# The front stages of a state-space phase packed into earlier slots, and its relu moved from ScalarE to VectorE

## The chip, the cores and the metric

The kernel runs on one core of one Trainium2 chip. The metric is the device time in microseconds (us) of one execution, lower is better. The engines of a core are TensorE (PE in the profile; PEld its weight loads), VectorE (DVE), ScalarE (ACT), GpSimd (POOL) and SyncE (SP), which here only issues transfers.

## What is computed

A decoder of two layers over 64 sequences of 128 tokens with 128 channels. Its first block, the only one that the diff touches, is a state-space layer with 16 states per channel:

```python
h = _norm(x, (1, 2)) @ w_in.T + b_in
h0 = h
hc = conv1d(h, conv_w, width 3) + conv_b
h = silu(_norm(hc, (2,)))
Bm = h @ w_B.T + b_B
Cm = h @ w_C.T + b_C
Delta = softplus((h @ w_d1.T + b_d1) @ w_d2.T + b_d2)
A_bar = exp(-Delta[..., None] * exp(A_log))
BX = (Delta * h)[..., None] * Bm[:, :, None, :]
# scan over the tokens: state = A_bar * state + BX
y = einsum('blfn,bln->blf', states, Cm) + D * h
out = _norm(y * silu(h0), (2,)) @ w_out.T + b_out + x0
x = _layernorm(x + out)
```

The later blocks (attention, cross attention, feed-forward, twice) follow phase by phase.

## The kernel before

`ssm_phase` keeps channels on the partitions and works on groups of NB = 4 sequences, so a tile is 128x512 in float32 and there are G = 16 groups. The work on a group has three parts.

The **front** makes what the scans need: the norm, `h`, the convolution, its norm, silu (through exponentials and logarithms only, so that one table of functions serves), the gate, one matmul for B and C (`pv`, 96 rows, three copies of the same 32) and one for the delta before its softplus (`pf`). Softplus is made as relu(z) + log(1 + exp(-|z|)): ScalarE writes |z| (step `absz`, L409), `ez`, `lz` and `relu` (L415), and GpSimd adds. For the matmuls that spread a row of C over all partitions, `bc3` holds B and C as three bfloat16 parts: `hi` (ScalarE, L406), `mid` (ScalarE, L417) and `lo` (GpSimd, L238), from the float32 copy `bcf` (step `bc`, L403). The rows of B in `bcf` go to DRAM (`rows`) and come back spread over the partitions into `bcopy`.

The **main** part is 16 slots, one per state. For state j: ScalarE makes `decay` = exp(a_j * delta) in PSUM (L447), GpSimd makes `bx` = bcopy * drive_u (L256), TensorE spreads the row of C into `pc[j % 2]` (L288), VectorE scans (L523) and multiplies with pc into `prod` (L529), TensorE adds the product into `py` (L276, matmul with the identity, two passes in float32).

The **tail** takes `py`, adds D * h (`y`, L503), gates, centres, normalises (`norm`, L507), multiplies with w_out (`out`, L337 and L338, four passes), and makes the last layer norm (`var2` L343, `ln2` L433, `rstd2` L435, L512 into `xo`).

Each engine has one program, written out by hand as `step(g, p, front, main, tail)` with 16 slots k. In slot k of step g TensorE makes pc for state k-1 and the y sum for state k-4, VectorE scan and product for state k-2, ScalarE decay k, GpSimd bx k. Behind this come the tail of group g-1, stage k, and then the front of group g+1, stage k+2 (`LEAD` = 2; front stages 0 and 1 of group g+2 fall in slots 14 and 15). `front_pe`, `front_act`, `front_dve`, `front_pool` and `tail_*` hold the stages. A step of a `Track` is a semaphore count: `step("x")` marks it, `at("x", g)` is what another engine waits for. Every engine takes its instructions in the order written. The buffers `f1`, `f2`, `f3`, `bcf`, `pf`, `pv` and `pt` exist once.

`drive` runs step -1 (front only), 0 to 15, and 16 (tail only); a front runs beside a main part in steps 0 to 14. Background transfers of weights and context for later phases are issued by ScalarE in slots 2 and 4 of the first 14 groups. The next phase begins when all engines have left this one.

Of the kernel before, what the change touches and what calls it, by code (L numbers as in the profile page):

```python
# [82 lines left out]
def ssm_phase(nc, S, W):  # L83
# [8 lines left out]
    with ExitStack() as ctx:  # L92
# [27 lines left out]
        rest = sb("rest", [96, N])  # L120
# [23 lines left out]
        vf = tr("vf", "sum sub ssum csum csub cssum clip")  # L144
        sf = tr("sf", "sq lnv rstd h conv csq clnv crstd e1 ln1 sg1 e2 ln2 sg2 bc hi absz ez lz relu mid")
# [34 lines left out]
        with nc.Block() as block:  # L180
            @block.sync
            def _(sp):
# [7 lines left out]
                def step(g, p, front, main, tail):  # L190
                    q = 1 - p
                    for k in range(SLOTS):
# [10 lines left out]
                        if front and k == 12:  # L203
                            sp.wait_ge(*sf.at("bc", g + 1))
                            sp.dma_start(S["rows"][q], bcf[0:STATES, :]).then_inc(stored_b, 16)
# [13 lines left out]
            def _(pool):  # L219
# [3 lines left out]
                def front_pool(k, g, q):  # L223
                    if k == 11:
                        pool.wait_ge(*sf.at("crstd", g))
                        gp.tensor_tensor(b4(zc[:]), b4(f1[:]), over(small[:, 7, :]), ALU.mult).then_inc(*gf.step("cz"))
                    if k == 12:
                        pool.wait_ge(*sf.at("sg1", g))
                        gp.tensor_tensor(hs[:, q, :], zc[:], f1[:], ALU.mult).then_inc(*gf.step("silu"))
                    if k == 13:  # L230
                        pool.wait_ge(*sf.at("sg2", g))
                        gp.tensor_tensor(b4(gate[:, q, :]), h0, b4(sig[:]), ALU.mult).then_inc(*gf.step("gate"))
                    if k == 14:
                        pool.wait_ge(*sf.at("hi", g))
                        gp.tensor_tensor(rest[:], bcf[:], bc3[:, q, :], ALU.subtract).then_inc(*gf.step("r1"))
                    if k == 16:
                        pool.wait_ge(*sf.at("mid", g))
                        gp.tensor_tensor(bc3[0:32, q, :], rest[0:32, :], bc3[0:32, q, :],  # L238
                                         ALU.subtract).then_inc(*gf.step("lo"))
                        gp.tensor_tensor(delta[:, q, :], f2[:], f3[:], ALU.add).then_inc(*gf.step("delta"))  # L240
                    if k == 17:
# [25 lines left out]
            def _(pe):  # L267
# [11 lines left out]
                def step(g, p, front, main, tail):  # L279
                    q = 1 - p  # L280
                    for k in range(SLOTS):
                        if u := unit(g, p, k, 1, main, tail):
                            gu, pu, j, r = u
                            if j == 0:
                                pe.wait_ge(*gf.at("lo", gu))
# [9 lines left out]
                def front_pe(k, g, q):  # L295
                    if k == 0:
                        pe.wait_ge(*vf.at("sum", g))
                        if begun(g - 1):
                            pe.wait_ge(*sf.at("relu", g - 1))
# [9 lines left out]
                    if k == 6:  # L309
                        pe.wait_ge(*sf.at("h", g))  # L310
                        mm(b4(pf[:]), W["conv"][:, 0, :], hpad[:, :, 0:SEQ], start=True, stop=False)
                    if k == 7:
                        for t in (1, 2):
                            op = mm(b4(pf[:]), W["conv"][:, t, :], hpad[:, :, t:t + SEQ], start=False, stop=t == 2)
# [10 lines left out]
                def tail_pe(k, g, q):  # L325
# [5 lines left out]
                    if k == 7:  # L331
# [1841 lines left out]
```

## Time and profile before

| | |
|---|---|
| median of 3 runs | 3474.93 us (3472.97 to 3476.51) |
| profiled execution, its own time | 3474.93 us |
| its span, first to last instruction | 3473.2 us |
| busy TensorE, VectorE, ScalarE, GpSimd | 3122.7, 1767.0, 1993.0, 1151.4 us |
| mean granted clock of TensorE | 0.953 |
| the edited phase | from 9 us to about 656 us |

Start times count from the first instruction of the span. A line such as L523 is a line of the kernel before. "[0.74 <-PE a_py L276]" behind an instruction says that its engine stood idle for 0.74 us ahead of it and that TensorE's L276 released it. "<-" between names reads as output from inputs, a leading `a_` marks tiles of this phase, and buffer numbers are left out.

### The profile page before, as it was taken

Reading aid. Unit: us, or ns where it says so; the run is one execution under the profiler, and the core shown is the slowest. Engines: PE = TensorE matmul, PEld = TensorE weight load, DVE = VectorE, ACT = ScalarE, POOL = GpSimd, SP = SyncE. Lnnn points to the kernel's source line nnn. Section 1 sums busy time; section 2 is a strip of 40 time slices with the busy share of each in tenths; the row PEclk is TensorE's granted clock in tenths of the full one; section 3 lists DMA queues with packets and bytes.
Section 4 is the critical chain, followed back from the end, with each engine's and each line's share of the span. In section 5 each row is a group of like instructions: output and inputs, shape, how many; then the busy total and the mean of one; then the engine's idle time right before and its main releaser. Section 6 shows DMA issues by size and latency. Waiting matters only on the chain. (4 is left out here: it accounts for less than half of the span.)

```text
span 3473.2 us, 44194 instructions
## 1 busy us (share of the span) xinstructions
PE 3122.7 (90%) x12438; PEld 1669.8 (48%) x12438; DVE 1767.0 (51%) x2623; ACT 1993.0 (57%) x3736; POOL 1151.4 (33%) x954
## 2 busy tenths in 40 slices
PE   5888888799999999957679999999998879999999
PEld 2333333477777777722234444444444634444443
DVE  5999999455555555589934333333333311111110
ACT  4676676266666666545657777777775523333333
POOL 4778778222222222256623333333332000000000
PEclk8999999799999999988889999999999979999999
DMA  3545544100000000011100000000001300000000
GB/s 99 165 141 159 159 140 141 47 18 22 16 22 18 20 22 16 14 45 48 42 22 14 14 18 14 14 14 14 14 17 43 124 27 19 21 21 21 18 18 15
DMA packets 104264, 159.17 MB, mean 46 GB/s; under 512 B 11904, under 2 KB 44560, under 8 KB 104208
## 3 DMA queue, kind: packets, MB, share of 16 engines
q1 hardware_dynamic: 97872, 144.89, 12.4%
q10 hardware_dynamic: 6336, 13.60, 1.3%
q8 instruction: 26, 0.43, 0.1%
q14 instruction: 30, 0.25, 0.0%
HBM read 85.77 MB, written 4.72 MB: 26 GB/s over the span
## 5 line engine op out<-in xcount | busy, mean ns | idle before, releaser
L1355 POOL TENSOR_TENSOR d_pr<-d_pr,d_keep 128x512 f32<-128x512 f32 x256 | 320.4, 1273 | 566.7 <-ACT d_pr L1513 566.7
L770 POOL TENSOR_TENSOR b_pn<-b_e,b_inv 128x616 f32<-128x616 f32 x128 | 161.3, 1260 | 605.4 <-DVE b_inv L951 605.4
L256 POOL TENSOR_TENSOR a_bx<-a_bcopy,a_drive_u 128x512 f32<-128x512 f32 x256 | 319.9, 1270 | 17.2 <-DVE a_state L523 11.9
L523 DVE TENSOR_TENSOR_SCAN a_state<-a_decay,a_bx 128x512 f32<-128x512 f32 x256 | 311.2, 1215 | 2.4 <-POOL a_bx L256 1.9
L276 PE MATMUL a_py<-a_prod,consts 128*128 128x512 f32 x512 | 293.2, 657 | 2.3 <-DVE a_t L503 1.2
L1908 PE MATMUL f_ph<-f_hb,wb 128*128 128x512 f32 x512 | 232.8, 599 | 6.3 <-ACT f_hb L1943 6.3
L447 ACT ACTIVATE a_decay<-a_delta,neg_a 128x508 f32<-128x508 f32 x256 | 174.1, 682 | 102.1 <-DVE a_state L523 101.9
L1908 PE MATMUL f_ph<-f_ha,wb 128*128 128x512 f32 x512 | 229.0, 596 | 2.3 <-DVE f_ha L1972 2.3
L926 DVE TENSOR_REDUCE b_peak<-b_pscore 128x8 f32<-128x616 f32 x128 | 102.3, 799 | 216.4 <-PE b_pscore L807 216.4
L876 ACT ACTIVATE b_yy<-b_py,y_bias 128x154 f32<-128x154 f32 x512 | 169.4, 382 | 67.6 <-PE b_py L816 67.5
L1577 DVE TENSOR_SCALAR d_ln<-d_pn 128x512 f32<-128x512 f32 (+1 forms) x160 | 101.8, 636 | 197.5 <-PE d_pn L1408 197.5
L816 PE MATMUL b_py<-b_cf,wb 128*128 128x154 f32 x1024 | 192.2, 311 | 8.9 <-ACT b_yy L876 4.6
L1408 PE MATMUL d_pn<-d_sq,consts 128*128 128x512 f32 (+1 forms) x320 | 168.8, 610 | 19.4 <-ACT d_sq L1476 18.9
L288 PE MATMUL a_pc<-a_bc,sel 96*128 96x512 bf16 x256 | 107.5, 420 | 85.1 <-DVE a_prod L529 83.7
L529 DVE TENSOR_TENSOR a_prod<-a_state,a_pc 128x512 f32<-128x512 f32 x256 | 175.9, 687 | 14.8 <-DVE a_state L523 2.8
L816 PEld LDWEIGHTS b_py<-b_cf,wb 128*128 128x128 f32 x1024 | 155.9, 192 | 52.2 <-issue 21.8
L1513 ACT ACTIVATE d_pr<-d_pscore 128x512 f32<-128x512 f32 x256 | 139.0, 596 | 71.0 <-PE d_pscore L1371 69.4
L1978 DVE TENSOR_TENSOR f_xo<-f_po,f_t 128x512 f32<-128x512 f32 x16 | 11.1, 692 | 328.0 <-ACT f_t L1952 328.0
L1556 DVE TENSOR_TENSOR d_qn<-d_pq,d_ln 128x512 f32<-128x512 f32 x128 | 88.5, 692 | 173.0 <-ACT d_ln L1484 173.0
L889 ACT ACTIVATE b_pt_sb<-b_ptr 77x512 f32<-77x512 f32 x256 | 137.9, 588 | 50.2 <-PE b_ptr L825 50.2
L1969 DVE SCALAR_TENSOR_TENSOR f_th<-f_th,f_pa 128x512 f32<-128x512 f32 x64 | 44.0, 688 | 239.9 <-ACT f_th L1935 239.9
L1908 PEld LDWEIGHTS f_ph<-f_hb,wb 128*128 128x128 f32 x512 | 96.6, 191 | 135.1 <-issue 116.4
(283 smaller groups left out, 6570.4 us busy)
## 6 DMA issues: line engine op xcount, KB each, us to landing
a_bcopy<-rows SPq DMA_DIRECT2D x256, 256.0 KB, 3.5
wb<-in_wb ACTq DMA_DIRECT2D x14, 480.0 KB, 3.7
a_xf<-in_x SPq DMA_DIRECT2D x16, 256.0 KB, 3.8
a_xt<-in_x ACTq DMA_DIRECT2D x16, 256.0 KB, 2.9
x<-a_xo SPq DMA_DIRECT2D x16, 256.0 KB, 2.3
b_xf<-x SPq DMA_DIRECT2D x32, 128.0 KB, 2.0
b_xt<-x SPq DMA_DIRECT2D x32, 128.0 KB, 2.0
x<-b_xo SPq DMA_DIRECT2D x32, 128.0 KB, 2.0
```

The costliest lines, as they stand in the source:

```text
L256: gp.tensor_tensor(bx[:, k % 4, :], bcopy[:, k % 4, :], drive_u[:, p, :], ALU.mult).then_inc(*bxt.step("bx"))
L276: mm(py[:], S["ident"][:], prod[:, j % 4, :], start=j == 0, stop=j == SLOTS - 1).then_inc(*pey.step("y"))
L447: A(b4(decay[k % 2][:])[:, :, 1:SEQ], b4(delta[:, p, :])[:, :, 1:SEQ], ACT.Exp, scale=S["neg_a"][:, k:k + 1]).then_inc(*exp_t.step("decay"))
L523: V.tensor_tensor_scan(state[:, j % 2, :], decay[j % 2][:], bx[:, j % 4, :], 0.0, ALU.mult, ALU.add).then_inc(*vs.step("scan"))
L529: V.tensor_tensor(prod[:, j % 4, :], state[:, j % 2, :], pc[j % 2][:], ALU.mult).then_inc(*vs.step("prod"))
L770: gp.tensor_tensor(heads(pn[:, j % 2, :]), heads(e[:, j % 2, :]), over(inv[:, j % 2, :], CTX), ALU.mult).then_inc(*pnt.step("n"))
L816: op = mm(py[:, NC * h:NC * (h + 1)], W["at"][:, 128 * (2 * i + h):128 * (2 * i + h + 1)], cf[:, q, :], start=True, stop=True)
L876: op = A(yy[:, q, :, 2 * i + h, :], py[:, NC * h:NC * (h + 1)].rearrange("p (b k) -> p b k", b=NB), ACT.Identity, bias=S["y_bias"][:, 2 * ...
L1355: gp.tensor_tensor(half, half, keep[:].unsqueeze(1).to_broadcast([128, QP, SEQ]), ALU.mult).then_inc(*gmt.step(f"m{odd}"))
L1408: mm(pn[:, 0:w], S["pair"], sq[:, bank, 0:w], start=True, stop=True).then_inc(*pen.step("n"))
L1513: A(pr[:, j % 2, odd, :], pscore[:, 512 * odd:512 * (odd + 1)], ACT.Exp, scale=16.0).then_inc(*ext.step(f"e{odd}"))
L1908: op = mm(ph[k % 2][:], w[:, i, 128 * c:128 * (c + 1)], src, start=i == 0, stop=i == FC - 1)
```

## The change

In the front, stages move: on GpSimd cz, silu, gate, delta and u one slot up, lo one up too; on TensorE the first tap of the convolution moves one slot down, to the other two; on ScalarE the statistics of the convolution's norm, silu's and the gate's exponentials, `lz` and `mid` move one up; on VectorE the convolution's centering (csum, csub) and variance sum one up, clip stays. In the tail, on TensorE `var`, `out` and `var2` move one slot down; ln2, rstd2 and L512 move one up. `relu` is done by VectorE (`tensor_scalar`, add the bias, then max with 0) and waits for `absz`. A second float32 copy of B's 16 rows, `brow` (double-buffered, step `row`), is made by ScalarE ahead of `bcf` and is what goes to DRAM; the tile `rest` goes away and its value is written over `bcf`. TensorE waits for `lo` in slot 0 instead of ahead of pc 0 in slot 1. The background transfers are issued in slots 6 and 9. All other lines of the kernel stay.

```diff
@@ -117,7 +117,7 @@
         bc3 = sb("bc3", [96, 2, N], BF16)
-        rest = sb("rest", [96, N])
+        brow = sb("brow", [STATES, 2, N])
         bcopy = sb("bcopy", [128, 4, N])
@@ -141,8 +141,8 @@
 
-        vf = tr("vf", "sum sub ssum csum csub cssum clip")
-        sf = tr("sf", "sq lnv rstd h conv csq clnv crstd e1 ln1 sg1 e2 ln2 sg2 bc hi absz ez lz relu mid")
+        vf = tr("vf", "sum sub ssum csum csub cssum clip relu")
+        sf = tr("sf", "sq lnv rstd h conv csq clnv crstd e1 ln1 sg1 e2 ln2 sg2 row bc hi absz ez lz mid")
         pef = tr("pef", "mean var h conv bc z")
@@ -201,8 +201,8 @@
                         if front and k == 12:
-                            sp.wait_ge(*sf.at("bc", g + 1))
-                            sp.dma_start(S["rows"][q], bcf[0:STATES, :]).then_inc(stored_b, 16)
+                            sp.wait_ge(*sf.at("row", g + 1))
+                            sp.dma_start(S["rows"][q], brow[:, q, :]).then_inc(stored_b, 16)
                         if front and k >= 13:
@@ -221,24 +221,25 @@
                 def front_pool(k, g, q):
-                    if k == 11:
+                    if k == 10:
                         pool.wait_ge(*sf.at("crstd", g))
                         gp.tensor_tensor(b4(zc[:]), b4(f1[:]), over(small[:, 7, :]), ALU.mult).then_inc(*gf.step("cz"))
-                    if k == 12:
+                    if k == 11:
                         pool.wait_ge(*sf.at("sg1", g))
                         gp.tensor_tensor(hs[:, q, :], zc[:], f1[:], ALU.mult).then_inc(*gf.step("silu"))
-                    if k == 13:
+                    if k == 12:
                         pool.wait_ge(*sf.at("sg2", g))
...
                         pool.wait_ge(*sf.at("hi", g))
-                        gp.tensor_tensor(rest[:], bcf[:], bc3[:, q, :], ALU.subtract).then_inc(*gf.step("r1"))
+                        gp.tensor_tensor(bcf[:], bcf[:], bc3[:, q, :], ALU.subtract).then_inc(*gf.step("r1"))
+                    if k == 15:
+                        pool.wait_ge(*sf.at("mid", g))
+                        gp.tensor_tensor(bc3[0:32, q, :], bcf[0:32, :], bc3[0:32, q, :],
+                                         ALU.subtract).then_inc(*gf.step("lo"))
+                        pool.wait_ge(*vf.at("relu", g))
+                        gp.tensor_tensor(delta[:, q, :], f2[:], f3[:], ALU.add).then_inc(*gf.step("delta"))
                     if k == 16:
-                        pool.wait_ge(*sf.at("mid", g))
-                        gp.tensor_tensor(bc3[0:32, q, :], rest[0:32, :], bc3[0:32, q, :],
-                                         ALU.subtract).then_inc(*gf.step("lo"))
-                        gp.tensor_tensor(delta[:, q, :], f2[:], f3[:], ALU.add).then_inc(*gf.step("delta"))
-                    if k == 17:
                         pool.wait_ge(*gf.at("delta", g))
@@ -279,10 +280,10 @@
                     for k in range(SLOTS):
+                        if main and k == 0:
+                            pe.wait_ge(*gf.at("lo", g))
                         if u := unit(g, p, k, 1, main, tail):
-                            gu, pu, j, r = u
-                            if j == 0:
-                                pe.wait_ge(*gf.at("lo", gu))
+                            _, pu, j, r = u
                             if begun(r - 2):
@@ -296,7 +297,7 @@
                         if begun(g - 1):
-                            pe.wait_ge(*sf.at("relu", g - 1))
+                            pe.wait_ge(*vf.at("relu", g - 1))
                         mm(pf[:, 0:NB], S["mean_all"][:], small[:, 0, :], start=True, stop=True
@@ -306,12 +307,11 @@
                         mm(pf[:], W["w_in"], f1[:], start=True, stop=True).then_inc(*pef.step("h"))
-                    if k == 6:
+                    if k == 7:
                         pe.wait_ge(*sf.at("h", g))
-                        mm(b4(pf[:]), W["conv"][:, 0, :], hpad[:, :, 0:SEQ], start=True, stop=False)
-                    if k == 7:
-                        for t in (1, 2):
-                            op = mm(b4(pf[:]), W["conv"][:, t, :], hpad[:, :, t:t + SEQ], start=False, stop=t == 2)
+                        for t in range(3):
+                            op = mm(b4(pf[:]), W["conv"][:, t, :], hpad[:, :, t:t + SEQ],
+                                    start=t == 0, stop=t == 2)
                         op.then_inc(*pef.step("conv"))
@@ -328,15 +328,15 @@
                         mm(pt[:], S["center"][:], t1[:], start=True, stop=True).then_inc(*pet.step("center"))
-                    if k == 7:
+                    if k == 8:
                         pe.wait_ge(*st.at("sq", g))
                         mm(pv[:], S["mean"][:], t2[:], start=True, stop=True).then_inc(*pet.step("var"))
-                    if k == 10:
+                    if k == 11:
                         pe.wait_ge(*vt.at("norm", g))
...
                         mm(pt[:], S["cw_out"][:], t1[:], start=False, stop=True).then_inc(*pet.step("out"))
-                    if k == 12:
+                    if k == 13:
                         if not isinstance(g, int) or g + 2 < G:
@@ -373,22 +373,22 @@
                         A(conv[:], pf[:], ACT.Identity, bias=W["conv_b"]).then_inc(*sf.step("conv"))
-                    if k == 9:
+                    if k == 8:
                         act.wait_ge(*vf.at("csub", g))
                         A(f2[:], f1[:], ACT.Square).then_inc(*sf.step("csq"))
-                    if k == 10:
+                    if k == 9:
                         act.wait_ge(*vf.at("cssum", g))
...
                         A(small[:, 7, :], small[:, 6, :], ACT.Exp, scale=-0.5).then_inc(*sf.step("crstd"))
-                    if k == 11:
+                    if k == 10:
                         act.wait_ge(*gf.at("cz", g))
...
                         A(f1[:], f1[:], ACT.Exp, scale=-1.0).then_inc(*sf.step("sg1"))
-                    if k == 12:
+                    if k == 11:
                         act.wait_ge(*vf.at("clip", g))
@@ -398,8 +398,12 @@
                         if begun(g - 1):
-                            act.wait_ge(*gf.at("r1", g - 1))
-                            act.wait_ge(stored_b, 16 * g)
+                            act.wait_ge(*gf.at("lo", g - 1))
+
+                        if begun(g - 2):
+                            act.wait_ge(stored_b, 16 * g - 16)
+                        A(brow[:, q, :], pv[0:STATES, :], ACT.Identity, bias=W["b_bc"][0:STATES, :]
+                          ).then_inc(*sf.step("row"))
                         A(bcf[:], pv[0:96, :], ACT.Identity, bias=W["b_bc"]).then_inc(*sf.step("bc"))
@@ -409,12 +413,10 @@
                         A(f2[:], f2[:], ACT.Exp, scale=-1.0).then_inc(*sf.step("ez"))
-                    if k == 15:
                         act.wait_ge(*sf.at("ez", g))
                         A(f2[:], f2[:], ACT.Ln, bias=1.0).then_inc(*sf.step("lz"))
-                        A(f3[:], pf[:], ACT.Relu, bias=S["b_delta"]).then_inc(*sf.step("relu"))
                         act.wait_ge(*gf.at("r1", g))
-                        A(bc3[0:64, q, :], rest[0:64, :], ACT.Copy).then_inc(*sf.step("mid"))
+                        A(bc3[0:64, q, :], bcf[0:64, :], ACT.Copy).then_inc(*sf.step("mid"))
 
@@ -428,7 +430,7 @@
                         A(t2[:], pt[:], ACT.Square, bias=S["c_bout"]).then_inc(*st.step("sq2"))
-                    if k == 14:
+                    if k == 13:
                         act.wait_ge(*pet.at("var2", g))
@@ -454,10 +456,10 @@
                         if main and not (isinstance(g, int) and g >= PARTS):
-                            if k == 2:
+                            if k == 6:
                                 part = at_columns(act, g * (CTOK // PARTS), CTOK // PARTS)
                                 act.dma_start(S["ctx"][:, part], S["in_ctx"][:, part]).then_inc(S["background"], 16)
-                            if k == 4:
+                            if k == 9:
                                 part = at_columns(act, g * WB_PART, WB_PART)
@@ -486,16 +488,23 @@
                         V.tensor_reduce(small[:, 1, :], b4(f2[:]), AX, ALU.add).then_inc(*vf.step("ssum"))
-                    if k == 9:
+                    if k == 8:
                         dve.wait_ge(*sf.at("conv", g))
...
                            op0=ALU.mult, op1=ALU.add).then_inc(*vf.step("csub"))
-                    if k == 10:
+                    if k == 9:
                         dve.wait_ge(*sf.at("csq", g))
                         V.tensor_reduce(small[:, 5, :], b4(f2[:]), AX, ALU.add).then_inc(*vf.step("cssum"))
+                    if k == 10:
                         V.tensor_scalar(b4(pf[:]), h0, -40.0, None, ALU.max).then_inc(*vf.step("clip"))
+                    if k == 14:
+                        dve.wait_ge(*sf.at("absz", g))
+                        if begun(g - 1):
+                            dve.wait_ge(*gf.at("delta", g - 1))
+                        V.tensor_scalar(f3[:], pf[:], S["b_delta"], 0.0, ALU.add, ALU.max
+                                        ).then_inc(*vf.step("relu"))
 
@@ -505,7 +514,7 @@
                         V.tensor_tensor(t1[:], pt[:], t3[:], ALU.mult).then_inc(*vt.step("norm"))
-                    if k == 15:
+                    if k == 14:
                         dve.wait_ge(*st.at("rstd2", g))
```

## Rows read from the trace of the kernel before

**Rows 1.** Busy us (instructions) of each engine in 80 to 640, PEclk; L512's first and last start.

```profile
80.00:640.00 560.00, 466.47 (x1099) 189.22 (x1098) 528.95 (x624) 370.44 (x664) 432.06 (x355) 0.92 0.46 148
...
L512 DVE SCALAR_TENSOR_TENSOR a_xo<-a_pt,vec,a_t x16: 744/751/752, 113.7 to 653.4; 128x512 f32<-128x512 f32 x16
```

**Rows 2.** Groups on VectorE, 80 to 640, and the page's L256: shapes, xcount | busy, mean ns | idle before.

```profile
L503 DVE SCALAR_TENSOR_TENSOR a_t<-a_hs,wa,a_py 128x512 f32<-128x512 f32 x16 | 11.9, 746 | 7.3 <-PE a_py L276 7.3
L512 DVE SCALAR_TENSOR_TENSOR a_xo<-a_pt,vec,a_t 128x512 f32<-128x512 f32 x15 | 11.3, 750 | 6.7 <-ACT a_t L435 6.7
...
L256 POOL TENSOR_TENSOR a_bx<-a_bcopy,a_drive_u 128x512 f32<-128x512 f32 x256 | 319.9, 1270 | 17.2 <-DVE a_state L523 11.9
```

**Rows 3.** VectorE's timeline over one group: start us, us, engine, line, op [idle before <-releaser].

```profile
226.43 0.68 DVE L484 TENSOR_TENSOR a_f<-a_xf,a_pf 128x512 f32<-128x512 f32 x1
...
244.31 0.68 DVE L491 TENSOR_REDUCE a_small<-a_conv 128x4 f32<-128x512 f32 x1
...
248.08 0.68 DVE L498 TENSOR_SCALAR a_pf<-a_hpad 128x512 f32<-128x512 f32 x1
248.68 1.21 DVE L523 TENSOR_TENSOR_SCAN a_state<-a_decay,a_bx 128x512 f32<-128x512 f32 x1
...
252.38 0.69 DVE L529 TENSOR_TENSOR a_prod<-a_state,a_pc 128x512 f32<-128x512 f32 x1
...
256.09 0.69 DVE L529 TENSOR_TENSOR a_prod<-a_state,a_pc 128x512 f32<-128x512 f32 x1
...
263.18 0.75 DVE L512 SCALAR_TENSOR_TENSOR a_xo<-a_pt,vec,a_t 128x512 f32<-128x512 f32 x1 [0.25 <-ACT a_t L435]
263.85 0.68 DVE L484 TENSOR_TENSOR a_f<-a_xf,a_pf 128x512 f32<-128x512 f32 x1
```

**Rows 4.** ScalarE's timeline over the same group.

```profile
243.43 0.69 ACT L375 ACTIVATE a_conv<-a_pf,wa 128x512 f32<-128x512 f32 x1 [2.83 <-PE a_pf L314]
...
246.99 0.68 ACT L447 ACTIVATE a_decay<-a_delta,neg_a 128x508 f32<-128x508 f32 x1
...
248.84 0.28 ACT L381 ACTIVATE a_small<-a_small,eps_t 128x4 f32<-128x4 f32 x1
...
249.92 0.69 ACT L447 ACTIVATE a_decay<-a_delta,neg_a 128x508 f32<-128x508 f32 x1 [0.56 <-DVE a_state L523]
...
255.99 0.67 ACT L403 ACTIVATE a_bcf<-a_pv,wa 96x512 f32<-96x512 f32 x1
...
257.13 0.68 ACT L447 ACTIVATE a_decay<-a_delta,neg_a 128x508 f32<-128x508 f32 x1
257.74 0.68 ACT L409 ACTIVATE a_f<-a_pf,vec 128x512 f32<-128x512 f32 x1
```

**Rows 5.** TensorE's timeline over the same group; xcount passes merged.

```profile
234.18 1.91 PE L276 MATMUL a_py<-a_prod,consts 128*128 128x512 f32 x2
...
251.75 1.02 PE L337 MATMUL a_pt<-a_xt,consts 128*128 128x512 f32 x2
...
253.47 0.38 PE L288 MATMUL a_pc<-a_bc,sel 96*128 96x512 bf16 x1
253.69 1.02 PE L276 MATMUL a_py<-a_prod,consts 128*128 128x512 f32 x2
254.55 1.02 PE L322 MATMUL a_pv<-a_hs,wa 128*96 128x512 f32 x2
```

**Rows 6.** Windows of 2 us, TensorE's granted clock in the column behind POOL.

```profile
230.00:232.00 2.00, 0.83 (x4) 0.51 (x3) 1.88 (x3) 1.08 (x3) 2.00 (x3) 0.73 0.30 80
232.00:234.00 2.00, 2.00 (x4) 0.68 (x3) 1.88 (x3) 0.69 (x1) 2.00 (x3) 0.50 0.88 194
```

**Rows 7.** ScalarE's timeline in the fill, group 0's front.

```profile
38.11 0.69 ACT L409 ACTIVATE a_f<-a_pf,vec 128x512 f32<-128x512 f32 x1 [0.45 <-PE a_pf L323]
...
40.02 0.67 ACT L415 ACTIVATE a_f<-a_pf,vec 128x512 f32<-128x512 f32 x1
40.59 0.62 ACT L417 ACTIVATE a_bc<-a_rest 64x512 bf16<-64x512 f32 x1
```

## The prediction

> **What bounds the kernel now.** I read the extent of the edited phase first: its last L512 starts at 653.4 us, and everything behind it waits for the phase's end and is untouched, so what the phase gains or loses is carried to the end one for one. In its steady part VectorE is busy 529 of 560 us, ScalarE 370, GpSimd 432 [rows 1]. Then the groups of instructions on VectorE: its idle time of any size stands ahead of L503 (it waits for the last y matmul, 7.3 us over 16) and L512 (for ScalarE, 6.7 us over 15) [rows 2]. Then VectorE's timeline over one group of four sequences: from one L484 to the next 37.42 us [rows 3]. VectorE is the bound, and it takes its instructions in the order written. So each microsecond that it waits is one of the period, unless another of its waits gets shorter.
>
> Its own work in that period: a scan with its product takes 1.855 (two pairs lie between the L529 at 252.38 and the one at 256.09), a plain pass 0.60 (L498 to the scan behind it), L491 0.71, L512 0.67 and L503, of the same kind, too [rows 3]. 16 x 1.855 + 7 x 0.60 + 0.71 + 2 x 0.67 = 35.9. Of the other 1.5 the two waits make 0.46 + 0.4 on the mean, the rest are small gaps ahead of products.
>
> **The change, part by part.** The front of group g+1 runs inside the main loop of group g, two slots ahead: its stage k sits in slot k-2, on each engine behind that slot's decay, product or pc matmul. On VectorE slot j holds scan and product j-2.
>
> *Relu on VectorE.* L415 leaves ScalarE, where it is spaced 0.57 from the next [rows 7], and a pass over 128x512 from PSUM comes to VectorE. The nearest form is L498, 0.60 [rows 3]; bounds 0.60 and 0.68, its whole duration. On the bounding engine that is +0.60 per group. The Trainium skill (ScalarE: Activation LUTs, Rules for kernel authors) would have relu on VectorE rather than on ScalarE because it is faster there per element; by the durations here, 0.67 on ScalarE and 0.68 for L498, fp32 gains nothing, and were the rule's factor of 3 to hold, this term would be an estimated 0.2 instead of 0.60.
>
> *The wait in front of it.* This is the main term. The relu stands in slot 12 behind product 10 and waits for absz (L409). absz stands in ScalarE's slot 12 behind decay 12, which itself needs scan 10; and its inputs are late. TensorE's slot 11 will be: pc10 (it needs product 8, whose buffer it takes), one y sum, the four passes of "out", which the diff moves from slot 10 to 11 and so ahead of bc, then bc. From the end of product 8: semaphore 0.04, pc 0.22, y 0.86, out 1.72, bc 1.02: bc is ready at +3.86 [rows 5]. Then ScalarE does the new "row", bcf, hi, decay 12 and absz: 0.04 + 0.57 + 0.57 + 0.57 + 0.61 + 0.68 = 3.04 [rows 4]. "row" covers 16 partitions against bcf's 96, but the same 512 elements in each, so I price it as bcf; below it 0.2 (a tiny activation such as the one at 248.84), above it 0.68. With 0.03 for the semaphore relu can start 6.93 us after product 8 ends. VectorE arrives there after two pairs, 3.71, less the 0.09 by which a product's end lies behind the next start: +3.62 [rows 3]. **Stall 3.3 us.** Even in the kernel as it stands absz ends at 258.42, 5.35 after product 8, which would be a stall of 1.7. Queued behind relu are scan 11 and all later ones, and with them decay 13, pc13 and bx 15 on the other engines.
>
> *Convolution and csum.* The first tap goes from slot 4 to 5, so all six passes follow pc4, which needs product 2; csum goes from VectorE's slot 7 to 6. From the end of product 2: 0.04 + 0.22 + 0.86 + six passes 2.58 + 0.16 for the last to end + conv activation with its semaphores 0.76 = 4.62, against VectorE's 3.62: stall 1.0. Now VectorE has one pair more and TensorE two passes fewer, and csum starts at 244.31, just after conv's end at 244.12 [rows 3 to 5]. When the L503 wait has come ahead of it, conv is not later by as much, and the stall is a little shorter. I take 0.9. Below: 0, if the L503 wait absorbs it; above: 4.4, if the taps and the y sum ahead of them run at half clock.
>
> *What gets shorter.* Behind the relu stall ScalarE is ahead: rstd2 ends 3.9 us after absz (decay 13 starts after scan 11 at 1.9, then 0.61 and two full activations at no more than absz's 0.71 with its semaphore), and VectorE reaches L512 after relu and two pairs, at 4.3, although L512 moves a slot up [rows 4]. So its wait (0.4 per group) goes: -0.4 [rows 2]. The L503 wait (0.46) stays: it comes from pc2 and the last y sum at half clock, and that part is unchanged. Gone, it would be another -0.46.
>
> *Hidden moves.* On GpSimd cz, silu, gate, delta and u move a slot up. Behind absz come ez, lz, mid at no more than 0.71 each, then lo, delta, bx14, u, bx15 and bx0 at no more than 1.27 each [rows 2]: bx0 is ready at 9.8, and scan 0 asks for it after relu, five pairs and four passes, at 12.4. TensorE's earlier wait for lo: lo ends at 3.4, slot 0 is reached behind product 13 at 7.5. Cost 0 for both; without that cover, what is late beyond it, at most a pass of 1.27. The row store starts with "row", the first of three copies, no later on SP's queue than with bcf; there are over 8 us until its first spread is used. The two background DMAs issue beside running activations; uncovered I bound them by a tiny activation, 0.3 us each in 14 groups. "rest" was storage only.
>
> *Fill and drain.* In the fill nothing overlaps: "row" adds 0.57 to ScalarE, filling a 0.45 wait for z; relu's 0.57 goes: -0.5 us once [rows 7]. The drain is the same serial chain.
>
> **Sum.** Per group 0.60 + 3.3 + 0.9 - 0.4 = 4.4 us. A front overlaps a main loop 15 times: +66; fill -0.5. Profiled span 3473.2 + 65.5 = 3538.7; outside the span lie 1.7 (3474.93 - 3473.2; the profiled execution is the median of the three). **3540 us**, 1.9% slower.
>
> **Rivals and chances.**
> A (0.66), the above. Its own range: "row" at 0.2, csum without a stall and no L503 wait give 2.7 per group; "row" at 0.68, csum 1.3 and the L512 wait kept give 5.3: 3515 to 3555.
>
> B (0.14): the stall is bound by ScalarE alone, because TensorE's slot 11 is out of the way earlier. From decay 8 to the start of absz are 10.75 us now, less 1.08 from 248.84 to 249.92, plus "row" 0.57 and absz 0.71: 10.95 [rows 4]. VectorE needs 0.60 + 0.60 + 4 x 1.855 + 0.61 = 9.2 from scan 6 to relu. Stall 1.75; with no csum stall +2.0 per group: 3504. For it: from 249.92 on ScalarE goes from one activation to the next. Against: pc10 must wait for product 8.
>
> C (0.12): TensorE falls to half clock in slot 11. The trace has it granted 0.50 (1.2 GHz) right after a stretch in which it was busy 0.83 of 2 us [rows 6], and a y pair then takes 1.91 instead of 1.02 [rows 5]. Longer stalls thin TensorE's work. At half clock slot 11 costs 3.8 more: 8.2 per group, 3597; in half of the groups 3568. The Trainium skill (TensorE: Matmul & The Clock Gate, What's actually happening) says that the reduced clock is the default state and activity lifts it; the trace agrees, with 0.50 behind the thin stretch. Against: 1.08 of 1.855 us in each of slots 6 to 10 is work.
>
> D (0.03), faster: relu is released before VectorE gets there, and the waits at L503 and L512 and the gaps ahead of products vanish with the lighter ScalarE: 0.60 - 0.46 - 0.4 - 0.6 = -0.86 per group, 3461. It takes a stall under 0.3 us to decide for it. But absz needs decay 12, and that needs scan 10: 0.04 + 0.61 + 0.68 + 0.03 behind it, against VectorE's 0.63, leaves 0.7.
>
> E (0.05), within 0.2% (7 us, about what a measurement of this kernel tells from no change): just that 0.7 with both old waits gone, 0.60 + 0.7 - 0.86 = +0.44 per group, 3481.
>
> **Range.** A's own, widened to the half of C and down to near B: 3508 to 3580. It leaves out B, D, E and the full C in part. Chances: slower 0.92, same 0.05, faster 0.03.
>
> **What would show it.** VectorE's idle time ahead of the new relu: 3.3 us in each of 15 groups, released by ScalarE's absz; under B 1.8, under C 7. Ahead of csum 0.9 each, released by conv. L512 without a wait. bc's matmul right behind "out". Period 41.8. Nothing changes behind the phase. I am wrong if absz comes early, if "row" is far from 0.57, or if slot 11 runs at half clock.

## The result and the profile after

| | before | changed |
|---|---|---|
| median us | 3475.72 | 3532.56 |
| ratio | | 1.0160 (95% interval 1.0144 to 1.0175) |
| profiled span us | 3473.2 | 3525.8 |
| period of a steady group us | 37.4 | 41.4 |

The changed kernel is 56.8 us slower; forecast were 3540 us and +66 for the loop. First VectorE's groups of instructions of the changed kernel (80 to 690 us, the columns as in [rows 2]). L512 and L521 are the former L503 and L512, L493 the former L491, L506 is the new relu:

```profile
L512 DVE SCALAR_TENSOR_TENSOR a_t<-a_hs,wa,a_py 128x512 f32<-128x512 f32 x15 | 11.1, 741 | 0.0
L506 DVE TENSOR_SCALAR a_f<-a_pf,vec 128x512 f32<-128x512 f32 x14 | 10.5, 750 | 53.6 <-POOL a_bcf L235 47.1 <-ACT a_f L413 6.5
L521 DVE SCALAR_TENSOR_TENSOR a_xo<-a_pt,vec,a_t 128x512 f32<-128x512 f32 x14 | 10.4, 744 | 0.0
...
L493 DVE TENSOR_REDUCE a_small<-a_conv 128x4 f32<-128x512 f32 x14 | 9.6, 685 | 13.0 <-ACT a_conv L375 13.0
```

Both old waits [rows 2] are gone. In their place stand 53.6 us ahead of relu and 13.0 ahead of csum. The releaser named for relu is mostly GpSimd's L235, because of two semaphores the view names the one that changed last: the only thing that relu waits for on GpSimd is the delta of the group before, long made. What it waits for is absz, as the next views show. VectorE's timeline over one group (compare [rows 3]):

```profile
176.43 0.69 DVE L493 TENSOR_REDUCE a_small<-a_conv 128x4 f32<-128x512 f32 x1 [0.93 <-ACT a_conv L375]
...
186.35 0.69 DVE L538 TENSOR_TENSOR a_prod<-a_state,a_pc 128x512 f32<-128x512 f32 x1
...
190.06 0.69 DVE L538 TENSOR_TENSOR a_prod<-a_state,a_pc 128x512 f32<-128x512 f32 x1
194.24 0.75 DVE L506 TENSOR_SCALAR a_f<-a_pf,vec 128x512 f32<-128x512 f32 x1 [3.49 <-POOL a_bcf L235]
194.91 1.21 DVE L532 TENSOR_TENSOR_SCAN a_state<-a_decay,a_bx 128x512 f32<-128x512 f32 x1
...
198.62 0.74 DVE L521 SCALAR_TENSOR_TENSOR a_xo<-a_pt,vec,a_t 128x512 f32<-128x512 f32 x1
```

Product 8 ends at 187.04, product 10 is done at 190.75, relu begins at 194.24: a hole of 3.49 us, 7.20 after product 8, where 6.93 was forecast. L521 follows product 12 without a wait. TensorE's timeline, same group (compare [rows 5]):

```profile
187.10 0.39 PE L289 MATMUL a_pc<-a_bc,sel 96*128 96x512 bf16 x1 [1.20 <-DVE a_prod L538]
187.32 1.02 PE L277 MATMUL a_py<-a_prod,consts 128*128 128x512 f32 x2
188.19 1.02 PE L337 MATMUL a_pt<-a_xt,consts 128*128 128x512 f32 x2
...
189.90 1.02 PE L322 MATMUL a_pv<-a_hs,wa 128*96 128x512 f32 x2
```

TensorE sits idle until product 8 lets pc10 go, and then everything stands in one line: y, out, and only at 189.90 bc, ready at 190.92, 3.88 after product 8 (forecast 3.86). ScalarE's timeline (compare [rows 4]):

```profile
190.10 0.69 ACT L432 ACTIVATE a_t<-a_pt,vec 128x512 f32<-128x512 f32 x1 [1.21 <-PE a_pt L338]
191.12 0.68 ACT L405 ACTIVATE a_brow<-a_pv,wa 16x512 f32<-16x512 f32 x1 [0.33 <-PE a_pv L322]
...
191.71 0.66 ACT L407 ACTIVATE a_bcf<-a_pv,wa 96x512 f32<-96x512 f32 x1
192.28 0.66 ACT L410 ACTIVATE a_bc<-a_pv,wa 96x512 bf16<-96x512 f32 x1
192.85 0.66 ACT L449 ACTIVATE a_decay<-a_delta,neg_a 128x508 f32<-128x508 f32 x1
193.46 0.66 ACT L413 ACTIVATE a_f<-a_pf,vec 128x512 f32<-128x512 f32 x1
```

It had waited 1.21 us for out and 0.33 for bc, then runs row, bcf, hi, decay 12 and absz back to back; absz ends at 194.12. Without these two waits absz would come 1.54 us earlier and the hole would still be 1.95 (an estimate from these rows): that part is ScalarE's own length, which rival B had at 1.75. The 16-partition row takes 0.68 us and shifts the next by 0.59.

In three of the 14 steady groups the hole is 5.20 instead. TensorE's timeline of one of them, and VectorE's:

```profile
228.73 1.87 PE L277 MATMUL a_py<-a_prod,consts 128*128 128x512 f32 x2
230.39 1.91 PE L337 MATMUL a_pt<-a_xt,consts 128*128 128x512 f32 x2
```

```profile
237.35 0.75 DVE L506 TENSOR_SCALAR a_f<-a_pf,vec 128x512 f32<-128x512 f32 x1 [5.20 <-POOL a_bcf L235]
```

There the y pair and the first two of out's four passes take 1.9 us instead of 1.02. Windows of 2 us (granted clock behind POOL's column, as in [rows 6]) show where the half clock lies now:

```profile
160.00:162.00 2.00, 2.00 (x4) 0.78 (x3) 2.00 (x3) 1.03 (x2) 2.00 (x3) 0.50 0.64 236
168.00:170.00 2.00, 1.82 (x6) 0.49 (x4) 1.97 (x4) 0.99 (x2) 0.00 (x0) 1.00 0.55 170
230.00:232.00 2.00, 2.00 (x3) 0.66 (x2) 1.97 (x3) 0.30 (x1) 2.00 (x3) 0.50 0.42 130
```

It is at 0.50 (1.2 GHz) from 160 us on, at slots 15 to 1, and back to full before TensorE does the last y sum of that group. Before, that sum ran at half clock [rows 5]; this is why the wait for it is gone. The kernel before has the same contrast in itself: its last y pair took 1.7 to 1.9 us in each of the nine steady groups with the L503 wait, and 1.02 to 1.24 in each of the five without. At 230, in one of the three long groups, it falls into slot 11. Last, L521's first and last start:

```profile
L521 DVE SCALAR_TENSOR_TENSOR a_xo<-a_pt,vec,a_t x16: 743/744/751, 115.8 to 713.8; 128x512 f32<-128x512 f32 x16
```

The last one starts at 713.8 against 653.4 [rows 1]: the phase is 60.4 us longer.

### The profile page after: what moved, and what is told of

Read it like the earlier page. It is cut to its first block and busy times, and to the rows that moved or that the text cites. A ratio compares the mean times of both kernels' runs of the same rounds, so it can differ in the third digit from the quotient of the medians.

```text
span 3525.8 us, 44249 instructions
## 1 busy us (share of the span) xinstructions
PE 3118.4 (88%) x12438; PEld 1661.3 (47%) x12438; DVE 1776.7 (50%) x2639; ACT 2002.8 (57%) x3736; POOL 1152.1 (33%) x954
```

## The experiments

All are timed against the kernel before on the same chip; its medians there were 3471.4 to 3472.7 us. Differences below are to those, for the changed kernel +56.8. An interval reaches some 6 us (in experiments 8, 10 and 11 some 3) to either side, so where two kernels lie 8 us apart the time alone does not settle it; there the waits in the traces do. Only part of each edit is shown; "..." marks what is left out.

**1. Relu alone back on ScalarE.**

```diff
                         A(f2[:], f2[:], ACT.Ln, bias=1.0).then_inc(*sf.step("lz"))
+                        A(f3[:], pf[:], ACT.Relu, bias=S["b_delta"]).then_inc(*sf.step("relu"))
...
-                        V.tensor_scalar(f3[:], pf[:], S["b_delta"], 0.0, ALU.add, ALU.max
-                                        ).then_inc(*vf.step("relu"))
```

> The changed kernel with relu alone put back on ScalarE, between lz and mid. Theory 1 (the cost is lateness: bc, hi, decay 12 and absz come some 3.4 us late on ScalarE, and whatever VectorE needs next from ScalarE inherits it): the wait moves and is not removed. About 1.0 us ahead of scan 12 (for decay 12) and about 3.1 ahead of L521's form in slot 14 (for rstd2); period 41.5 us, about 3533 us, as the changed kernel. Theory 2 (the cost is the new cross-engine wait of relu itself): the 3.5 us and the 0.67 pass are gone, period 37.3, about 3470 us.

Measured +53.5 (1.0151, 1.0134 to 1.0168). VectorE's groups, 80 to 690 us:

```profile
L526 DVE TENSOR_TENSOR_SCAN a_state<-a_decay,a_bx 128x512 f32<-128x512 f32 x241 | 292.9, 1216 | 10.8 <-ACT a_decay L449 10.2 <-POOL a_bx L256 0.6
...
L515 DVE SCALAR_TENSOR_TENSOR a_xo<-a_pt,vec,a_t 128x512 f32<-128x512 f32 x15 | 11.3, 751 | 42.0 <-ACT a_t L437 42.0
```

The hole is about the same size (0.7 + 2.9 us a group), in two pieces: 10.2 us over the scans for decay 12, 42.0 ahead of the tail's last instruction for rstd2, period 41.2. The relu's own wait was not the cost; it was only the first instruction to meet a late ScalarE.

**2. Relu on VectorE in slot 14, and 3. with the tail's last instruction in slot 15 as well.**

```diff
+                    if k == 16:
                         pool.wait_ge(*vf.at("relu", g))
...
-                    if k == 16:
+                    if k == 17:
                         pool.wait_ge(*gf.at("delta", g))
...
-                    if k == 14:
+                    if k == 16:
                         dve.wait_ge(*sf.at("absz", g))
```

Experiment 3 has besides:

```diff
-                    if k == 14:
+                    if k == 15:
                         dve.wait_ge(*st.at("rstd2", g))
```

> The changed kernel with relu still on VectorE, but in slot 14 instead of 12 (delta and u one slot later with it). Theory 1: the wait moves to scan 12 (1.0 us, for decay 12) and to the last instruction of the tail in slot 14 (2.5 us, for rstd2), the sum stays at 3.5; about 3532 us. Theory 2: relu no longer finds absz missing, so the 3.5 us go: period 37.9, about 3480 us.

> As the run with relu in slot 14, and the tail's last instruction back in slot 15. Theory 1: rstd2 is then ready before VectorE asks; only the wait of about 1.0 us ahead of scan 12 for decay 12 stays. Period 39.0, about 3497 us. Theory 2: as before, about 3480 us, nothing ahead of scan 12.

Measured +56.6 (1.0163, 1.0146 to 1.0180) and +43.6 (1.0124, 1.0107 to 1.0141). VectorE's groups of the first:

```profile
L533 DVE TENSOR_TENSOR_SCAN a_state<-a_decay,a_bx 128x512 f32<-128x512 f32 x239 | 290.5, 1216 | 10.3 <-ACT a_decay L450 10.3
...
L522 DVE SCALAR_TENSOR_TENSOR a_xo<-a_pt,vec,a_t 128x512 f32<-128x512 f32 x15 | 11.3, 751 | 32.9 <-ACT a_t L438 32.9
...
L507 DVE TENSOR_SCALAR a_f<-a_pf,vec 128x512 f32<-128x512 f32 x14 | 10.4, 742 | 0.0
```

Relu waits for nothing, and nothing is won: 10.3 us go to decay 12, 32.9 to rstd2, and in three groups product 11 waits 1.8 to 1.9 us for pc11, of which more below. The groups of the second:

```profile
L533 DVE TENSOR_TENSOR_SCAN a_state<-a_decay,a_bx 128x512 f32<-128x512 f32 x241 | 293.0, 1216 | 11.4 <-ACT a_decay L450 10.7 <-POOL a_bx L258 0.6
L539 DVE TENSOR_TENSOR a_prod<-a_state,a_pc 128x512 f32<-128x512 f32 x241 | 165.6, 687 | 33.9 <-issue 22.8 <-DVE a_state L533 0.2
L513 DVE SCALAR_TENSOR_TENSOR a_t<-a_hs,wa,a_py 128x512 f32<-128x512 f32 x16 | 11.9, 744 | 7.2 <-PE a_py L278 7.2
L522 DVE SCALAR_TENSOR_TENSOR a_xo<-a_pt,vec,a_t 128x512 f32<-128x512 f32 x15 | 11.2, 745 | 0.0
```

The wait for rstd2 is gone as forecast, but period and time are not where they should be (41.0, not 39.0). L539, the products, waits 22.8 us that the profile puts to "issue": each time product 11, 1.6 to 1.9 us, once in each of 13 groups. The timelines of TensorE and VectorE say for what:

```profile
186.10 1.91 PE L278 MATMUL a_py<-a_prod,consts 128*128 128x512 f32 x2
...
191.60 0.38 PE L290 MATMUL a_pc<-a_bc,sel 96*128 96x512 bf16 x1
```

```profile
192.08 0.69 DVE L539 TENSOR_TENSOR a_prod<-a_state,a_pc 128x512 f32<-128x512 f32 x1 [1.59 <-issue]
```

The y pair and part of out ran at half clock, and pc11 came only at 191.60, behind y, out, bc and z; product 11 starts at 192.08. At full clock the same line of work would have been some 1.4 us shorter (an estimate from the spacings there) and let it in almost in time. So here rival C came in every group, and the L513 wait came back too (7.2). I had not priced pc11 behind z.

**4. out back in slot 10.**

```diff
-                    if k == 11:
+                    if k == 10:
                         pe.wait_ge(*vt.at("norm", g))
```

> The changed kernel with the four passes of out back in TensorE's slot 10, all else as changed. If bc's place behind them sets the chain, absz comes 1.72 us earlier and the wait ahead of relu falls from 3.5 to about 1.8; period 39.7, about 3507 us. If ScalarE alone sets it (rival B), nothing changes: 3532 us. The longer waits of 5.2 us in three groups, in which out ran at half clock, should go too.

Measured +31.8 (1.0093, 1.0076 to 1.0110), 25 less than the changed kernel.

```profile
L506 DVE TENSOR_SCALAR a_f<-a_pf,vec 128x512 f32<-128x512 f32 x14 | 10.5, 751 | 29.1 <-POOL a_bcf L235 25.4 <-ACT a_f L413 3.7
```

29.1 over 14 is 2.08 per group, between 1.86 and 2.13 in each, with no half-clock outlier; period 40.04. So the place of out is 1.4 of the 3.5 us, and the three long groups are gone with it. Not the whole 1.72 of its passes is won. One group of this run, VectorE's product 8, TensorE's pc10 and ScalarE's row:

```profile
183.63 0.69 DVE L538 TENSOR_TENSOR a_prod<-a_state,a_pc 128x512 f32<-128x512 f32 x1
```

```profile
184.72 0.38 PE L289 MATMUL a_pc<-a_bc,sel 96*128 96x512 bf16 x1
```

```profile
187.02 0.68 ACT L405 ACTIVATE a_brow<-a_pv,wa 16x512 f32<-16x512 f32 x1 [0.24 <-PE a_pv L322]
```

pc10 starts 0.40 us after product 8's end (184.32) instead of 0.06, because out now stands ahead of it, in slot 10; that 0.34 is what is missing. ScalarE still waits 0.24 for bc, so TensorE's line is still the later one; ScalarE's own would leave 1.88 (rival B's mechanism, 1.75 by its sum).

**5. First tap back in slot 4. 6. Without the row copy.**

```diff
+                    if k == 6:
+                        pe.wait_ge(*sf.at("h", g))
+                        mm(b4(pf[:]), W["conv"][:, 0, :], hpad[:, :, 0:SEQ], start=True, stop=False)
                     if k == 7:
-                        pe.wait_ge(*sf.at("h", g))
-                        for t in range(3):
...
+                        for t in (1, 2):
```

```diff
-                        A(brow[:, q, :], pv[0:STATES, :], ACT.Identity, bias=W["b_bc"][0:STATES, :]
-                          ).then_inc(*sf.step("row"))
...
-                        gp.tensor_tensor(bcf[:], bcf[:], bc3[:, q, :], ALU.subtract).then_inc(*gf.step("r1"))
+                        gp.tensor_tensor(rest[:], bcf[:], bc3[:, q, :], ALU.subtract).then_inc(*gf.step("r1"))
```

> The changed kernel with the convolution's first tap back in TensorE's slot 4. If the 0.93 us wait ahead of csum comes from all six passes standing behind pc4, two passes come out of that chain and hpad is ready 0.7 us before pc4: conv 0.64 us earlier, wait 0.3, period 40.8, about 9 us less than the changed kernel. If something else holds csum (ScalarE late), no change.

> The changed kernel without the row copy: B's rows go to DRAM from bcf as before, and the r1 difference has its own tile again. If the 16-partition copy costs what bcf costs on the chain to absz, the wait ahead of relu falls by 0.57 and the time by 8.6 us against the changed kernel; if it is priced by its 16 partitions, by under 3 us.

Both +48.7 (1.0141, 1.0125 to 1.0158, and 1.0140, 1.0123 to 1.0157), 8 less than the changed kernel. The csum wait of the first, the relu wait of the second:

```profile
L494 DVE TENSOR_REDUCE a_small<-a_conv 128x4 f32<-128x512 f32 x14 | 9.6, 686 | 6.1 <-ACT a_conv L376 6.1
```

```profile
L502 DVE TENSOR_SCALAR a_f<-a_pf,vec 128x512 f32<-128x512 f32 x14 | 10.5, 750 | 42.0 <-POOL a_rest L235 36.6 <-ACT a_f L409 5.4
```

csum: 0.93 to 0.44 (0.3 was expected), period 40.92. Row: 3.50 to 2.94 in the usual group, period 40.85: it costs 0.56, what bcf costs.

**7. The kernel before with relu on VectorE, and nothing else.**

```diff
+                    if k == 14:
+                        dve.wait_ge(*sf.at("absz", g))
...
+                        V.tensor_scalar(f3[:], pf[:], S["b_delta"], 0.0, ALU.add, ALU.max
+                                        ).then_inc(*vf.step("relu"))
...
```

> The kernel before with one part of the change alone: relu on VectorE in slot 12, all stages where they were. absz ends 5.35 us after product 8 there and VectorE arrives at 3.62: wait 1.85, plus the pass 0.67, less the wait of 0.4 ahead of the tail's last instruction. +2.1 us per group, 32 us slower than before. If the wait were hidden by the lighter ScalarE: +4 us.

Measured +19.1 (1.0054, 1.0037 to 1.0071). VectorE's relu:

```profile
L503 DVE TENSOR_SCALAR a_f<-a_pf,vec 128x512 f32<-128x512 f32 x14 | 10.5, 751 | 29.8 <-POOL a_rest L235 19.4 <-ACT a_f L410 10.4
```

The usual wait is 1.77 (forecast 1.85) and four groups have 3.0 to 3.2. The total is less than 32 us because the usual period is 38.66, only 1.3 longer: both old waits vanish in nearly every group, where I had removed one.

**8. The kernel before with ln2 and rstd2 in slot 13.**

```diff
-                    if k == 14:
+                    if k == 13:
                         act.wait_ge(*pet.at("var2", g))
```

> The kernel before with one part alone: ln2 and rstd2 one slot up, to ScalarE's slot 13, and so ahead of lz, relu and mid. The wait ahead of L512 (0.25 to 0.94 us per group) goes, and mid and delta come 1.3 us later, which GpSimd covers: 6 us faster than before. If the half-clock stretch drifts into the room, the gain is taken back by the wait ahead of L503 and it is within 0.2%.

Measured -3.2 (0.9996, 0.9986 to 1.0006): no difference.

```profile
L523 DVE TENSOR_TENSOR_SCAN a_state<-a_decay,a_bx 128x512 f32<-128x512 f32 x240 | 291.7, 1215 | 9.4 <-POOL a_bx L256 8.4 <-ACT a_decay L447 0.7
...
L512 DVE SCALAR_TENSOR_TENSOR a_xo<-a_pt,vec,a_t 128x512 f32<-128x512 f32 x15 | 11.2, 744 | 0.0
```

L512's 6.7 us [rows 2] are gone, and the scans now wait 8.4 us for bx (0.4 per group, for the later u). I had called that covered; it wasn't.

**9. The changed kernel and 10. the kernel before, each with the y sum ahead of pc.**

```diff
+                        sum_y(g, p, k, main, tail)
                         if u := unit(g, p, k, 1, main, tail):
...
-                        sum_y(g, p, k, main, tail)
```

> The changed kernel with one edit on TensorE: in every slot the y sum stands ahead of pc. The y sum's product is long there, so it runs while TensorE would wait for pc's product, and 0.86 us come out of both chains that start with the end of a product. Theory 1: wait ahead of relu 3.5 to 2.64, ahead of csum 0.93 to 0.1, period 39.7, about 26 us less than the changed kernel. If those waits are ScalarE's own lateness: no change.

> The kernel before with the same edit alone. The wait ahead of L503 (0.46 per group) goes at any clock, since the last y sum no longer stands behind pc2. If that is all: -7 us. But groups of before without that wait have 0.94 ahead of L512 instead of 0.25, so ScalarE's chain may take most of it back: within 0.2%, with the L512 wait near 0.9 in every group.

Measured +50.3 (1.0146, 1.0129 to 1.0163) and +2.0 (1.0005, 0.9996 to 1.0015). VectorE's relu in two neighbouring groups of experiment 9, and TensorE's out in the same two:

```profile
194.00 0.75 DVE L506 TENSOR_SCALAR a_f<-a_pf,vec 128x512 f32<-128x512 f32 x1 [2.68 <-POOL a_bcf L235]
...
235.62 0.75 DVE L506 TENSOR_SCALAR a_f<-a_pf,vec 128x512 f32<-128x512 f32 x1 [4.38 <-POOL a_bcf L235]
```

```profile
187.89 1.07 PE L337 MATMUL a_pt<-a_xt,consts 128*128 128x512 f32 x2
...
227.84 2.00 PE L337 MATMUL a_pt<-a_xt,consts 128*128 128x512 f32 x2
```

At full clock (1.07 us for the pair) the wait is 2.68, against the 2.64 expected, and the period 39.93. But only one group in three is so. In the others out runs at half clock (2.00), the wait is 4.1 to 4.4 and the period 41.3 or 41.6. csum's wait is 0.25 (expected 0.1). Seven of the 26 us came. TensorE's work ahead of slot 11 does not tell the two apart; windows of 2 us, first of the group that kept its full clock, then of the one that lost it (TensorE's busy time is the first column behind the comma, the granted clock stands behind POOL's):

```profile
186.00:188.00 2.00, 0.80 (x4) 0.26 (x3) 1.97 (x3) 1.94 (x4) 2.00 (x2) 1.00 0.78 193
188.00:190.00 2.00, 2.00 (x6) 0.84 (x6) 1.97 (x3) 1.61 (x4) 2.00 (x3) 1.00 0.39 129
...
226.00:228.00 2.00, 0.80 (x3) 0.33 (x3) 1.97 (x3) 1.94 (x4) 2.00 (x2) 0.94 0.79 196
228.00:230.00 2.00, 2.00 (x4) 0.93 (x4) 1.97 (x3) 1.39 (x3) 2.00 (x3) 0.50 0.35 133
```

In experiment 10 the L503 wait goes, and a product (product 11 in eleven groups) waits 0.97 once in nearly every group instead. The L512 wait stays at 0.2 to 0.3, where 0.9 had been expected.

**11. A version for the speed: before, the y sum first, rstd2 in slot 13, lz and relu (on ScalarE) in slot 12, delta ahead of lo.**

```diff
-        gf = tr("gf", "cz silu gate r1 lo delta u")
+        gf = tr("gf", "cz silu gate r1 delta lo u")
...
```

> The kernel before with the y sum first, ln2 and rstd2 in ScalarE's slot 13, lz and relu (still on ScalarE) in slot 12, and on GpSimd delta ahead of lo. Both old waits should go without a new one ahead of the scans: 0.86 per group, period 36.6, 12 us less than before. If ScalarE is short of time in slots 8 to 14, decay 13 is late instead and under 0.2% is left.

Measured -5.7 (0.9985, 0.9975 to 0.9994): 0.15% faster than the kernel before, by less than expected. VectorE's waits from 80 to 640 us:

```profile
DVE a_prod L530 <- DVE a_state L524: 11.7, 14, 1.0
```

Both old waits and the one for bx are gone, and 14 waits of up to 1.0 ahead of a product are new. Two groups without one have periods of 36.1 and 36.2 instead of 37.3. TensorE's timeline ahead of the one at 218.35 us:

```profile
210.82 2.07 PE L338 MATMUL a_pt<-a_xt,consts 128*128 128x512 f32 x2 [0.29 <-DVE a_t L508]
...
217.88 0.38 PE L290 MATMUL a_pc<-a_bc,sel 96*128 96x512 bf16 x1
```

out ran at half clock (2.07 us a pair), and the pc that this product needs came at 217.88, behind y, bc and z. The same line of work as in experiment 3.

**12. The changed kernel with out in slot 10, first tap in slot 4, relu on ScalarE and the tail's last instruction in slot 15.**

> The changed kernel with the named causes undone together: out in slot 10, first tap in slot 4, relu on ScalarE, the tail's last instruction in slot 15. Left of the change are row, the front's stages one slot up, and var and var2 one slot down. From the run with out in slot 10, absz ends 5.6 us after product 8; then scan 12 finds decay 12 ready and scan 13 waits 0.7 for decay 13 (relu and mid stand ahead of it); csum 0.45 and norm 0.5 stay. Period 38.2, about 3484 us, 48 less than the changed kernel. If the sum of the single effects is wrong by some further cost of the moved stages: over 3495.

Measured +11.6 (3484.33 us; 1.0043, 1.0026 to 1.0060). The total is as expected, the parts only half, so that the total is partly luck: decay 13 is waited for, 0.65 per group. The norm wait of 0.5 does not exist; I had taken the 7 us of the drain for it. Instead csum waits 0.8 to 1.7 in the first five groups, and in these the period is 38.1 to 39.6, in the later ones, with csum at 0.44, it is 37.5, about that of the kernel before. In the two with 1.6 and 1.7 the matmul for h ran at half clock (1.80 and 1.91 us instead of 1.02); what makes the other three longer is open.

## Why the prediction was right, and where it was off

**The relu wait** (forecast 3.3): 3.50 in the usual group, and by its own parts: bc ready 3.88 after product 8 (3.86), row spaced 0.59 (0.57), absz done 7.08 after product 8 (6.90, the difference being mostly 0.20 from bc's end to row instead of 0.04), relu 0.12 behind it (0.03). Experiments 4, 6 and 9 each take one link out: at full clock 1.4, 0.56 and 0.81 us go, for links priced 1.72, 0.57 and 0.86. The 1.72 came short by the 0.34 that out, in slot 10, holds pc10 back. The forecast tied the cost to relu's place behind absz; experiments 1 and 2 show that the lateness of ScalarE is the cost wherever it is met.

**Relu's pass**: 0.67 spaced (194.24 to 194.91) for 0.60; it takes 0.75 us against 0.68 for L498. The Trainium skill (ScalarE: Activation LUTs, Rules for kernel authors) puts relu on VectorE and gives the advantage per element, up to about 3, for bf16. These tiles are float32, so the factor does not bear on them, and relu took 0.67 us on ScalarE and 0.75 on VectorE.

**csum**: 0.93 for 0.9; experiment 5 shows the first tap behind half of it.

**The L512 wait** (-0.4): gone, as forecast.

**The hidden moves**, priced at nothing, cost nothing: the scans waited neither for decay nor for bx in 80 to 690 us.

```profile
L532 DVE TENSOR_TENSOR_SCAN a_state<-a_decay,a_bx 128x512 f32<-128x512 f32 x238 | 289.0, 1214 | 0.0
```

**The L503 wait**, kept in the sum at 0.46: this step failed. The forecast took the half clock at the last y sum as unchanged. It went, because the half-clock stretch now lies ahead of slot 3. That is 6 us: 7.3 before, of which 1.22, in the last step, stand in both kernels.

**Rival C** (0.12), half clock in slot 11 in every or every second group: it came in three of 14, with 1.7 us each instead of 3.8, since only y and half of out ran slow. The Trainium skill (TensorE: Matmul & The Clock Gate, What's actually happening) has activity release the clock from its throttled default; the rows agree in so far as the clock fell behind slots in which TensorE did little (0.80 of 2 us in experiments 3 and 9) and rose during full ones (0.50 and then 0.96 at 230 to 234 us in the changed kernel, TensorE busy 2.00 of 2 us in both windows). But it did not fall behind every such slot: experiment 9 has 0.80 of 2 us ahead of both outcomes. Which groups it hits, no sum of mine could tell.

**The count.** Over the 13 full groups in the middle, from scan 0 to scan 0, the period grew by 4.42 us (41.76 from 37.34), with 0.67 + 3.87 (the three long ones included) + 0.93 - 0.4 - 0.46 = 4.6, less 0.2 in smaller gaps; forecast 4.4. That the two agree so closely is partly luck: the wait ahead of relu was 0.57 larger on the mean than forecast, for the most part by the three long groups, and the pass 0.07, and the L503 wait and the smaller gaps took 0.66 of it back. I multiplied by 15. But the step with the first front grew by only 1.8 us (relu waited 1.53 there) and that with the last by 2.7 (before had a 1.43 wait there that is gone): 4.3 us of the miss. The fill is 1.3 us shorter where 0.5 was forecast, the drain 0.2. With 57.5 for the 13 this makes the 60.4, against 65.5.

**The rest of the program** was to stay as it was. In the profiled pair it is 7.9 us shorter (2811.9 against 2819.8 behind the last L521, or L512); the profiled run of the changed kernel is 5 us below its median, so some 3 us remain. No line there changed; why is open.

## What to carry to other kernels

In a loop of engines that each take their work in written order, the slot of a consumer matters only after asking when its producer's producers can start: count from the last product they all need, through every instruction queued between, and compare with the consumer's own path. If the chain is late, moving the consumer or the operation to another engine only renames the wait (experiments 1 and 2); shorten the chain, by taking unneeded work out from in front of it (experiment 4). And before a wait is counted as gain, ask who is second: experiments 8 and 10 removed a wait and got another at least as large.

## What the runs showed of the hardware

The half-clock stretches of TensorE come back with the loop. In the changed kernel one stands at slots 15 to 1 in each of the steady groups, and a second one falls on slot 11 in every fourth group, at a period of 41.4 us. In experiment 3 (41.0) the second comes in each of 13 groups, in experiments 1 and 2 (41.2 and 41.3) once and three times, in experiments 4, 5 and 6 (40.0, 40.9 and 40.85) never or once. These runs differ in more than their period, and a stretch on the path lengthens the period itself, so that the period decides is not shown. Where a stretch fell on the critical matmuls it cost that group 1.4 to 1.9 us, more than most of the edits tried here won. An activation over 512 elements costs as much on 16 partitions as on 96: 0.68 us for L405 and 0.66 for L407.
